# A selective-scan recurrence of 64 steps: 1024-token units for 512-token chunks, B rows by broadcast DMA

### What is the reference?

```
x = x + 0.5 * ffn(layernorm(x))          # router picks 1 of 8 experts per token
x = x + mixer(layernorm(x))
x = x + 0.5 * ffn(layernorm(x))

def mixer(x):                            # B=2, L=1024, D_INNER=256, D_STATE=16
    xc, z = split(x @ W_in); xc = silu(conv4(xc) + conv_b)
    dt_r, Bm, Cm = split(xc @ W_x)       # 64, 16, 16 columns
    dt = softplus(dt_r @ W_dt + b_dt);  A = -exp(A_log)
    for t: h = exp(dt_t * A) * h + (dt_t * xc_t) * B_t;  y_t = sum_s(h * C_t)
    y = (y + xc * D_skip) * silu(z)
    return layernorm(y @ W_out) * ln_g + ln_b
```

### What was edited?

- The 64 steps are 64 units (batch b, half h, state s) of a whole sequence: 1024 tokens of one half. Every scan starts from the constant 0.0. The memory carry, its clearing and ScalarE's copies into it are gone.
- B is no longer spread by TensorE and copied by ScalarE. SyncE stores B and C in fp32 from bc_rest to a DRAM array bc_rows (four stores, one a chunk, all ahead of the loads), and loads a row of it, 4 KB, into all 128 partitions for each unit: 64 loads, in a ring of four in the space of w1_sb. Load k waits until dBx of unit k - 4 is made.
- C is still spread by TensorE, now by two matmuls of 512 into one buffer of two banks, which is free when the product before is done. dA has two buffers of two banks, y_bank takes the last two. The list POOL_STATES is empty, so that every product H * C is VectorE's.
- dBx is in a ring of three, hC in a ring of three, H in a ring of four. GpSimd waits for all four dtx chunks, ScalarE for all four dt chunks.
- gate(g) multiplies in place in silu_z. The projection of a batch (8 token tiles) is put in one piece between the batches, into the banks of y_bank, and after the last unit.
- As w1_sb is overwritten, SyncE loads w1 again (8 loads) when the recurrence is over, and the second feed-forward's first weight copy waits for it.
- All engines' unit loops are unrolled in the program. VectorE's subtraction result goes to bc_left (the space of xn_tok), and some semaphores are replaced by the helper chain.

The core of the diff:

```diff
+        bc_rows = nc.dram_tensor("bc_rows", (2 * S, N), F32).ap()
-        SLOTS = 4
+        H_RING, X_RING, HC_RING = 4, 3, 3
+        B_RING, C_RING, HCP_RING = 4, 2, 2
...
+        UNITS = [(b, h, s) for b in range(B) for h in range(NH) for s in range(S)]
+        POOL_STATES = ()
...
+        def recurrence_sync(sp):
+            for c in range(NC):
+                sp.wait_ge(M["bc_full_ready"], c + 1)
+                sp.dma_start(bc_rows[:, chunk[c]], bc_rest[SECOND:P, c, :]).then_inc(M["bc_stored"][c // CPB], 16)
+            for k, (b, h, s) in enumerate(UNITS):
+                if h == 0 and s == 0:
+                    sp.wait_ge(M["bc_stored"][b], 16 * CPB)
+                if k >= B_RING:
+                    sp.wait_ge(M["dBx_ready"], k - B_RING + 1)
+                sp.dma_start(B_sb[:, k % B_RING, :], bc_rows[s, batch[b]].partition_broadcast(P)
+                             ).then_inc(M["B_loaded"][k % B_RING], 16)
...
+            sp.wait_ge(M["dBx_ready"], len(UNITS))
+            sp.wait_ge(M["summed"], len(dve_units))
+            for e in range(E):
+                sp.dma_start(w1_sb[:, e * 2 * F:(e + 1) * 2 * F], w1[e]).then_inc(M["w1_again"], 16)
...
+            def inject(k):
+                b, h, s = UNITS[k]
+                pool.wait_ge(M["B_loaded"][k % B_RING], 16 * (k // B_RING + 1))
+                if k >= X_RING:
+                    pool.wait_ge(M["scan_done"], k - X_RING + 1)
+                nc.gpsimd.tensor_tensor(dBx[:, k % X_RING, :], dtx[:, h, batch[b]], B_sb[:, k % B_RING, :],
                                         ALU.mult).then_inc(M["dBx_ready"], 1)
...
+            pool.wait_ge(M["dtx_ready"], NC)
...
+            def scan(k):
+                dve.wait_ge(M["dBx_ready"], k + 1)
+                dve.wait_ge(M["dA_ready"], k + 1)
...
+                nc.vector.tensor_tensor_scan(H[:, k % H_RING, :], dA_bank[k % 2], dBx[:, k % X_RING, :], 0.0,
+                                             ALU.mult, ALU.add).then_inc(M["scan_done"], 1)
+            def product(k):
+                n = dve_index[k]
+                dve.wait_ge(M["C_psum"], n + 1)
+                dve.wait_ge(M["scan_done"], k + 1)
+                if n >= HC_RING:
+                    dve.wait_ge(M["summed"], n - HC_RING + 1)
+                nc.vector.tensor_tensor(hC[:, n % HC_RING, :], H[:, k % H_RING, :], C_bank, ALU.mult
+                                        ).then_inc(M["hC_ready"], 1)
+            def gate(g):
+                b, h = divmod(g, NH)
+                dve.wait_ge(M["summed"], (g + 1) * len(dve_units) // (B * NH))
+                nc.vector.tensor_tensor(silu_z[:, h, batch[b]], y_bank, silu_z[:, h, batch[b]], ALU.mult
+                                        ).then_inc(M["yz_ready"], 1)
+            for k, (b, h, s) in enumerate(UNITS):
+                scan(k)
+                if k >= 1 and s == 1 and (b or h):
+                    gate(b * NH + h - 1)
+                if k - 1 in dve_index:
+                    product(k - 1)
+            product(len(UNITS) - 1)
+            gate(B * NH - 1)
...
+            def decay(k):
+                b, h, s = UNITS[k]
+                if k >= 2:
+                    act.wait_ge(M["scan_done"], k - 1)
+                nc.scalar.activation(dA_bank[k % 2], dt[:, h, batch[b]], ACT.Exp,
+                                     scale=neg_A[:, h * S + s:h * S + s + 1]).then_inc(M["dA_ready"], 1)
...
+            def spread(k):
+                b, h, s = UNITS[k]
+                if dve_index[k] >= 1:
+                    pe.wait_ge(M["hC_ready"], dve_index[k])
+                for q in range(CPB):
+                    mm = nc.tensor.matmul(psum[:, 4 + q, :], pick_row[:, S + s:S + s + 1].broadcast_to([P, P]),
+                                          bc_parts[:, b * L + q * CH:b * L + (q + 1) * CH], start=True, stop=True)
+                mm.then_inc(M["C_psum"], 1)
...
+            spread(dve_units[0])
+            for k, (b, h, s) in enumerate(UNITS):
+                if s == 0:
+                    if h or b:
+                        pe.wait_ge(M["yz_ready"], b * NH + h)
+                    if h == 0 and b:
+                        project(b - 1)
+                        pe.wait_ge(M["o_ready"], b * CPB)
+                    skip(b, h)
+                n = dve_index.get(k)
+                if n is not None and n + 1 < len(dve_units):
+                    spread(dve_units[n + 1])
...
+                if n is not None:
+                    pe.wait_ge(M["hC_ready"], n + 1)
+                    add(hC[:, n % HC_RING, :], M["summed"], s == S - 1)
+            project(B - 1)
```

More of the change, by code:

```diff
@@ L660, in macaron_kernel, with two_banks @@
         chunk = [slice(c * CH, (c + 1) * CH) for c in range(NC)]
[L661 to L666, removed]
-        POOL_GROUP = NG - 1
-        def scale_rows(engine, g, done):
+        batch = [slice(b * L, (b + 1) * L) for b in range(B)]
+        TB = L // P
+        def two_banks(at):
+            return psum[:, at:at + 2, :].rearrange("p k t -> p (k t)")
@@ L678, in recurrence_gpsimd @@
-        def recurrence_gpsimd(pool):
[L679 to L684, removed]
-                                        ALU.mult).then_inc(M["dBx_ready"], 1)
[L687 to L692, removed]
+            return engine.tensor_tensor(x_tok[:, rows], x_tok[:, rows], xn_tok[:, rows], ALU.add)
@@ L700, in recurrence_vector @@
         def recurrence_vector(dve):
[L701 to L716, removed]
@@ L817, in recurrence_scalar @@
+            act.wait_ge(M["neg_A_ready"], 1)
+            act.wait_ge(M["dt_ready"], NC)
+            for k, (b, h, s) in enumerate(UNITS):
+                decay(k)
+                if b >= 1 and h == 0 and s == 3:
+                    rows_out(b - 1)
+            rows_out(B - 1)
             norm_scalar(act, M["out_norm"], y_tok)
         def recurrence_tensor(pe):
-            def spread(bank, row, c, done):
-                nc.tensor.matmul(bank, pick_row[:, ds(row, 1)].broadcast_to([P, P]),
-                                 bc_parts[:, c * CH:(c + 1) * CH], start=True, stop=True).then_inc(done, 1)
@@ new lines, in add, with skip @@
+            def add(source, done, last):
+                for q in range(CPB):
+                    mm = nc.tensor.matmul(psum[:, 6 + q, :], ident[:], source[:, q * CH:(q + 1) * CH],
+                                          start=False, stop=last)
+                mm.then_inc(done, 1)
+            def skip(b, h):
+                for q in range(CPB):
+                    nc.tensor.matmul(psum[:, 6 + q, :], D_diag[:, h, :], xc[:, h, b * L + q * CH:b * L + (q + 1) * CH],
+                                     start=True, stop=False)
@@ new lines, in project @@
+            def project(b):
+                pe.wait_ge(M["yz_ready"], (b + 1) * NH)
+                for t in range(TB):
+                    bank = psum[:, 6 + t // GROUP, (t % GROUP) * D:(t % GROUP + 1) * D]
+                    at = slice(b * L + t * P, b * L + (t + 1) * P)
+                    for h in range(NH):
+                        mm = nc.tensor.matmul(bank, silu_z[:, h, at], W_out_sb[:, h, :], start=(h == 0),
+                                              stop=(h == NH - 1))
+                    mm.then_inc(M["o_psum"], 1)
@@ L905, in _ @@
             def _(sp):
-                pass
+                recurrence_sync(sp)
             @block.gpsimd
@@ L934, in _ @@
             def _(dve):
-                for h in range(NH):
-                    nc.vector.sem_inc(M["scan_done"][h], 2)
                 dve.wait_ge(loaded_m, 16 * M_LOADS)
```

220 lines of the change are left out of this document (67 added, 153 removed).

### What did one profiled run look like?

One profiled execution on the slowest core, in us unless ns is written; L12 is line 12 of the kernel. 1 busy time (PEld: TensorE's weight loads), 2 busy tenths in 40 slices (PEclk: granted clock), 3 DMA queues, 4 the chain that ended last, 5 costly groups with the idle time before them and its releaser, 6 DMA issues. The chain is left out here.

```text
span 552.0 us, 7399 instructions
## 1 busy us (share of the span) xinstructions
PE 394.0 (71%) x1958; PEld 257.3 (47%) x1959; DVE 413.2 (75%) x620; ACT 246.7 (45%) x502; POOL 279.7 (51%) x194
## 2 busy tenths in 40 slices
PE   4759999918964058666867686779677165999990
PEld 4749899916321023222323232333224254899980
DVE  4374444437979999999999999999997767444443
ACT  2203333306698155554555565546552341333330
POOL 2025666516015466666666666666660302676751
PEclk9559999968995569999999999999999585999996
DMA  8931111130000000000000000000000020111115
GB/s 250 328 96 33 44 39 45 36 90 1 0 1 0 0 0 0 0 2 0 1 0 0 0 1 0 0 1 0 1 0 0 1 77 14 35 43 43 40 36 162
DMA packets 22164, 19.59 MB, mean 35 GB/s; under 512 B 4097, under 2 KB 19010, under 8 KB 22146
## 3 DMA queue, kind: packets, MB, share of 16 engines
q1 hardware_dynamic: 19202, 13.34, 8.2%
q0 software_dynamic: 2944, 6.04, 4.0%
HBM read 13.20 MB, written 6.16 MB: 35 GB/s over the span
## 5 line engine op out<-in xcount | busy, mean ns | idle before, releaser
L683 POOL TENSOR_TENSOR phase<-dtx,phase 128x1024 f32<-128x1024 f32 x64 | 153.7, 2403 | 79.6 <-DVE phase L706 79.6
L838 PE MATMUL psum<-phase,ident 128*128 128x512 f32 x256 | 129.8, 630 | 56.4 <-DVE phase L714 49.8
L706 DVE TENSOR_TENSOR_SCAN phase<-psum,carry,phase 128x512 f32<-128x512 f32 x128 | 156.6, 1264 | 0.1
L781 ACT ACTIVATE psum<-dt,neg_A 128x512 f32<-128x512 f32 x128 | 88.4, 692 | 106.5 <-POOL phase L683 68.6
L838 PEld LDWEIGHTS psum<-phase,ident 128*128 128x128 f32 x256 | 44.4, 193 | 117.4 <-DVE phase L714 77.4
L558 PE MATMUL psum<-phase 128*128 128x128 f32 x736 | 95.3, 284 | 4.5 <-ACT phase L493 2.8
L558 PEld LDWEIGHTS psum<-phase 128*128 128x128 f32 x736 | 87.3, 195 | 12.0 <-ACT phase L493 6.4
L339 POOL DMA_INDIRECT phase<-xn_rows,gather_row x46 | 46.4, 1009 | 91.5 <-DVE gather_row L415 57.3
L450 DVE TENSOR_TENSOR phase<-phase,psum 128x512 f32<-128x512 f32 x46 | 31.7, 688 | 65.8 <-PE psum L558 60.4
L714 DVE TENSOR_TENSOR phase<-phase,psum 128x1024 f32<-128x1024 f32 x63 | 75.1, 1192 | 0.0
L345 POOL DMA_INDIRECT y_rows<-phase,scatter_row x46 | 51.4, 1118 | 23.7 <-ACT phase L500 12.5
(11 more groups left out here) (151 smaller groups left out, 384.8 us busy)
## 6 DMA issues: line engine op xcount, KB each, us to landing
w_sb<-ffn_w SPq DMA_DIRECT2D x8, 512.0 KB, 8.3
w_sb<-ffn_w SPq DMA_DIRECT2D x8, 256.0 KB, 7.8
xn_rows<-xn_tok SPq DMA_DIRECT2D x8, 256.0 KB, 3.1
xnT<-y_rows SPq DMA_DIRECT2D x8, 256.0 KB, 3.6
out<-x_tok SPq DMA_DIRECT2D x4, 256.0 KB, 2.4
phase<-xn_rows,gather_row POOLq DMA_INDIRECT x46
y_rows<-phase,scatter_row POOLq DMA_INDIRECT x46
W_in_sb<-attn_W_in SPq DMA_DIRECT2D x1, 256.0 KB
```

The lines of the kernel that those rows point to most:

```text
L683: nc.gpsimd.tensor_tensor(dBx[:, parity], dtx[:, :, chunk[c]], B_sb[:, parity:parity + 1, :].broadcast_to([P, NH, CH]), ALU.mult).then_inc ...
L706: nc.vector.tensor_tensor_scan(H[:, slot, h, :], dA_bank[h], dBx[:, slot % 2, h, :], carry[:, ds(s * NH + h, 1)], ALU.mult, ALU.add).then_ ...
L781: nc.scalar.activation(dA_bank[h], dt[:, h, chunk[c]], ACT.Exp, scale=neg_A[:, ds(s + h * S, 1)]).then_inc(M["dA_ready"][h], 1)
L838: mm = nc.tensor.matmul(y_bank[h], ident[:], hC[:, parity, h, :], start=(s == 0), stop=last)
```

### How long did it take before?

| What | us |
|---|---|
| median of 3 runs | 540.54 |
| lowest and highest run | 536.22, 541.72 |
| span of the profiled execution | 552.0 |
| mixer's recurrence and its last projection | 193.7 to 427.8 of the span |
| VectorE busy over the span | 413.2 |

### What was predicted before the run?

VectorE was taken to bound the recurrence. Start -1.8, units -10.5, carry's clearing -0.1, gates +1.2, change of batch +4.0 and end +2.4 sum to -4.8 us: 540.5 - 4.8 = 535.7 us, range 529 to 548.

### Faster or slower?

The kernel now needs 1.1% less time.

| What | before | after |
|---|---|---|
| median of the runs, us | 540.76 | 534.50 |
| lowest and highest | 536.22, 541.72 | 533.66, 535.35 |
| profiled execution: span, us | 552.0 | 533.6 |
| first scan to last statistics, us | 234.1 | 230.1 |

The ratio of the times is 0.9887 with a 95% interval of 0.9847 to 0.9927, so the change makes the kernel 1.1% faster (0.7 to 1.5%). Forecast were 535.7 us and a difference of -4.8 us; measured are 534.5 and -6.3. The prediction's bound of 1% is 5.4 us, and the interval reaches from -8.3 to -3.9 us: the times leave open on which side of the bound the change lies.

What follows compares the result with a forecast made beforehand.

Steps and rivals of the forecast that it cites:

- The prediction's bound of 1%: Whole kernel: differences of about 1%, 5.4 us, can be told from no change; chance 0.41 of faster by over 1%.
- The unit: Recurrence on VectorE: one scan and product take 3.31 us instead of 3.48, over 62 units -10.5 us (-11.8 to -3.7).
- the prediction's straight line through 421 ns: VectorE's scan length: from a 128-element scan of 421 ns, 2.05 ns an element with the value's 56 ns removed.
- the lower bound: VectorE's 1024-element scan: occupies 2.17 to 2.30 us; 2.19 was taken, near the lower end.
- The first rival: VectorE's unit: shrinks less, to 3.42 us, gaining 3.7 instead of 10.5; sum +2 us, 542.5 us; chance 0.22.
- The start: Before the first product: contention removed -4.0 us, first dBx exposed 2.40 us, second scan waits 0.2; in all -1.8 us.
- Gates, change of batch, end: VectorE's waits for TensorE: three gates +1.2 us, product(33) between batches +4.0, last product to last statistics +2.4.
- the second rival: Recurrence: unit 3.29 us, gates and batch change cost less as TensorE's latency overlaps; -9 us, 531.5 us; chance 0.16.
- B by DMA: 64 loads of 512 KB in the recurrence: 158 GB/s wanted, 1.45 us a load at 361 GB/s, priced at nothing.
- The low rate of the earlier trace rows: Two row broadcasts of 64 KB ran at 108 GB/s, 133 at full share; taken as the bad end for B loads.
- the halved 180 of the prediction: Loads of B: halving 361 GB/s gives 180 GB/s and 2.9 us a load, still hidden.
- the fourth rival: Recurrence: TensorE falls to its lower clock, a unit needs 4.3 us and more; +64 us, 600 us; chance 0.03.

Runs made afterwards that it cites:

- The experiments with the single waits: Kernel before, GpSimd waiting for all four dtx chunks before its first dBx: mixer 262.8 us; changed kernel, GpSimd starting at the third dtx chunk: 533.82 us.
- The second look at before: The kernel before, unchanged, profiled once more: time 536.9 us, span 534.8 us, mixer 263.3 us.

### Why was the prediction right?

**What bounds.** VectorE, before and after. The parts of the account leave nothing for the other engines' removed work, which was priced at nothing. Right: only idle times that the prediction named are left on VectorE.

**The unit.** 3.31 us forecast, 3.31 measured; the scan was to take 2.26 to 2.30 and takes 2.28. The split that I assumed from L953 (0.056 us for a value read per partition) measured 0.06 to 0.07, and the start of a scan 0.05. The mechanism is right; that the number is exact to 0.01 us has luck in it. By the measured 1.198 us of a scan of 512 from a constant, the prediction's straight line through 421 ns gives 2.23 us for 1024 elements, and 2.28 were measured: an element of the second half cost 2.12 ns where the line has 2.02. The operand taken too small and this offset one another in part, and the value chosen above the lower bound did the rest. The first rival, in which the unit shrinks little, falls with this.

**The start.** Contention removed, -4.0, and the first dBx exposed, +2.5: as forecast. The experiments with the single waits show both halves.

**Gates, change of batch, end.** The three new waits are where they were forecast and in the forecast's order of size, each a bit shorter: 0.29 for 0.4, 3.8 for 4.0, 2.0 for 2.4, together 0.9 us. For the last two a part of it is measured: a group of 32 projection matmuls takes 3.81 us, not twice 2.05. The rest I put down to my letting an engine start only when the last record before it had ended; no run tests this. It is the second rival in small, whose sum lay 4 us under the forecast.

**B by DMA.** Priced at nothing, and nothing it was: 3.6 us to landing, against a limit of 10.8. The low rate of the earlier trace rows does not come from a repeated row alone. Whether its 512-byte rows or the tiny loads beside it made it low, no run tried. The second load of w1 cost nothing either: its transfers ran from 409 to 421 us, and the first weight copy that needs them came at 453 us without waiting for a DMA. The Trainium skill's report of half rate at rows a large power of two apart (DMA: Bandwidth & Descriptors, "Latency and other measured facts") does not carry over to rows at distance zero: 316 GB/s here, far above the halved 180 of the prediction.

**TensorE's clock.** 0.98 over the recurrence; the fourth rival falls. The idle time of about 1 us in each unit did not move it, as it had not before.

**From trace to time.** I took the difference from a profiled execution that was 11.5 us over the median, on the ground that the recurrence does not depend on it. The second look at before bears that out: 263.3 us in both. The times themselves are a weak witness for a forecast of 4.8 us: before scatters from 536 to 543 us and the changed kernel from 532 to 539, so that 534.5 next to 535.7 is in part luck. What confirms the prediction is the stretch, part by part.

### What carries over to other kernels?

Price an instruction's fixed part by its operands: here an initial value read per partition cost 0.06 us of every scan, as much as the start of a second scan (0.05). One short scan and one pair of similar instructions elsewhere in the trace gave a band that held the measured value. When steps are made longer, look in the in-order queues for what used to be spread between them: here the projection of a whole batch stood ahead of one C spread and gave back 3.8 of 10.4 us, until the C spreads were moved ahead in TensorE's order. Compare stretches between fixed instructions, not spans: the same mixer repeated within 0.1 us in executions whose spans differed by 17.

### What did the runs show that I had not expected?

The slot-tile loop of the feed-forwards has two rhythms with the same instructions. In the first profile of before, two transposes that start neighbouring tiles, in TensorE's timeline:

```profile
70.78 0.27 PE L547 MATMUL psum<-ident,phase 128*128 128x128 f32 x1
...
73.98 0.27 PE L547 MATMUL psum<-ident,phase 128*128 128x128 f32 x1
```

and in the profile after:

```profile
70.25 0.27 PE L546 MATMUL psum<-ident,phase 128*128 128x128 f32 x1
...
73.04 0.27 PE L546 MATMUL psum<-ident,phase 128*128 128x128 f32 x1
```

In the first, the tiles come every 2.79 us at the beginning, then one takes 3.42, and from there on they alternate between about 3.0 and 3.2 to the end, in both feed-forwards. In the second profile of before, in the two of the changed kernel and in those of all the edited kernels nearly all of them come every 2.79 us. Over some 40 tiles the 0.3 us are most of the 17 us between the two spans of before. What throws the loop out of its faster rhythm stays open; no run tried it. It does not explain the scatter of the times (536 to 543 us for before): with the faster rhythm throughout, what lies outside the mixer still took from 271.5 us (second profile of before) to 277.4 (the kernel with doubled loads). That scatter is larger than what most of the edits here are worth, and its cause is open too.
